# Layer 2's attention from turned scores with the minimum folded in, and a last feed-forward with two quarters in flight

## The chip, the cores and the metric

One Trainium2 chip; the program runs on 8 of its cores, each with its own share of the batch. The time is device microseconds of the slowest core. The kernel before takes 563.05 us, the median of 3 runs (561.61 to 563.59). TensorE, VectorE (DVE in the rows), ScalarE (ACT), GpSimd (POOL) and SyncE (SP, which here only issues DMAs) each run a list of instructions in order; semaphores tie them together.

## The reference

Two layers on `x` of 32 x 256 x 256 (batch, tokens, features), 16 heads of 16 features. Layer 1: `tgt + self_attn(LN(tgt), mask) + memory @ Wg.T + bg`, then a feed-forward of 1024 with relu. Layer 2: self attention that is causal and lets a router drop blocks of 64 tokens, then cross attention to `memory`, then a feed-forward. The parts that matter here:

```python
# layer 1
score = jnp.einsum('bshd,bthd->bhst', q, k) / math.sqrt(HD)
score = score + (1.0 - mask[:, None, :, :]) * -1000000000.0
p = jax.nn.softmax(score, axis=-1)
# layer 2, self attention: the router looks at batch 0's keys alone
keep0 = jax.nn.sigmoid(r[0, :, 0]) > 0.5
scores = jnp.where(allowed_pos[None, None], scores, NEG)
scores = jnp.where(causal[None, None], -jnp.inf, scores)
p = jax.nn.softmax(scores, axis=-1)
# layer 2, cross attention
scores = jnp.einsum('bhqd,bhkd->bhqk', q, k) / jnp.sqrt(jnp.float32(Dh))
p = jax.nn.softmax(scores, axis=-1)
out = jnp.einsum('bhqk,bhkd->bhqd', p, v)
```

## The kernel before

Each core holds five batches: batch 0, which every core computes as far as the router needs it, and its four own. `ATTENTIONS` lists 13 attentions (kind, batch): five of layer 1 (kind 0), then four self attentions (kind 1) and four cross attentions (kind 2) of layer 2, mixed: (1,1) (1,2) (1,3) (2,1) (1,4) (2,2) (2,3) (2,4). I count them from 0, so layer 2 is attentions 5 to 12. A slot is one head; 208 heads make 208 slots, and every engine runs the same list slot by slot, each step `lag` slots behind its head: minimum 0, `exps` 1, `turn` 2, `high` and `low` 3, products 4, sums 5. Among the heads stand pieces, put into slots by `schedule` and `OFFSETS`: the layer norm, transposes, q, k and v of the attention to come ("build"), and the output product and the feed-forward of the one that is past.

Values that need more precision than one pass of TensorE gives are kept in parts: q and k as three bf16 parts (six products stacked in 96 rows of `QS` and `KS`, one matmul each for 128 queries), the probabilities as fp16 high and low half (`PH`, `PL`), weights and activations of 256x256 products as high and low (`XH`, `XL`), three matmuls for one.

One head: `scores` (line 901) makes 256 x 256 negated scores in PSUM (`SC`). `minimum` takes the row minimum on VectorE, for kinds 0 and 1 together with the mask's addition and into SBUF (`PR`, line 673), for kind 2 alone (line 667). `exps` (line 554) makes two exponentials on ScalarE, into `PR`, with the minimum as bias. `turn` (line 912) transposes `PR` on TensorE into `PT` in PSUM, four blocks, three for kind 1. `high` (line 541) copies `PT` to `PH` on ScalarE, `low_half` (line 693) makes `PL` = `PT` - `PH` on VectorE, and `products` (line 928) multiplies both by `V`; a column of ones in `V` gives the sum. `PT` has two buffers, `PH` and `PL` three. Every fourth head `sums` adds up the parts of four heads, and GpSimd scales them (line 505).

SyncE runs one list, `plan`, sorted by slot. A half attention (8 heads) needs 12 DMAs (lines 409 and 410) that copy `parts` into `QS` and `KS`, after GpSimd has made the last part (lines 477 and 479). The ring of `QS` and `KS` holds three halves. Loads of inputs and the stores of the output stand in the same list.

A feed-forward goes by four quarters: `up` (12 matmuls, lines 870 to 872) into bank 1, relu on ScalarE into `hf` (line 595), high half on ScalarE (line 601), low half on GpSimd (line 493), `down` (12 matmuls) into bank 0; then VectorE adds the result to `X` (line 761).

Of the kernel before, what the change touches and what calls it, by code (L numbers as in the profile page):

```python
# [7 lines left out]
BF16 = mybir.dt.bfloat16  # L8
# [26 lines left out]
BLOCKED = 1e30  # L35
FUTURE = 3e38
# [29 lines left out]
EXP_LAG, TURN_LAG, SPLIT_LAG, AV_LAG, OUT_LAG = 1, 2, 3, 4, 5  # L66
RING_P, RING_T = 3, 3
GROUP = 4
NG = H // GROUP

# [4 lines left out]
HEADS = H * len(ATTENTIONS)  # L75

# [27 lines left out]
ROUTER = ("rsums", "rkeys", "rmeans", "rhidden", "rscores", "rmask")  # L104


def schedule():
# [12 lines left out]
    for g, (a, b) in enumerate(ATTENTIONS):  # L120
# [24 lines left out]
        if a != 1:  # L145
            n = 1 if a == 0 else 4
            add(end, "ffn0" if a == 0 else "ffn1", b, (o["stats1"], f"stats{n}"), (o["norm1"], f"norm{n}"),
                (o["tr1"], f"tr{n}"), (o["up0"], "up0"), (o["up1"], "up1"), (o["down0"], "down0"),
                (o["down0"] + 1, f"row{n}"), (o["up2"], "up2"), (o["down1"], "down1"), (o["up3"], "up3"),
                (o["down2"], "down2"), (o["down3"], "down3"))  # L150
# [7 lines left out]
LAST_SLOT = max(HEADS + OUT_LAG, PIECES[-1][0] + 1)  # L158
# [13 lines left out]
BANK_OF = {"tr0": 2, "tr2": 2, "tr3": 2, "qk0": 2, "qk1": 2, "v": 2, "router": 2,  # L172
# [6 lines left out]
def bank_of(name, stage):  # L179
    if name == "trc":  # L180
        return 0 if stage == "ffn0" else 2
    return BANK_OF.get(name)


def uses():
    banks = [[], [], []]
    for _, name, stage, b in PIECES:
        use = BEGINS.get(name, name)
        bank = bank_of(use, stage)
        if bank is not None and (use, stage, b) not in banks[bank]:  # L190
            banks[bank].append((use, stage, b))
# [13 lines left out]
def program(nc, x, ctx_in, mask, weights, small, rows, rw1, out):  # L205
    with ExitStack() as stack:
# [18 lines left out]
        QS = [sb(f"QS{r}", [ROWS, HH, S], BF16) for r in range(3)]  # L225
        KS = [sb(f"KS{r}", [ROWS, HH, S], BF16) for r in range(3)]
# [15 lines left out]
        nmax = sb("nmax", [P, RING_P, TT])  # L242
        PH = [sb(f"PH{n}", [P, KC * TT, P], FP16) for n in range(RING_T)]
# [37 lines left out]
        AV = ps("AV", [P, TT * GROUP, VC])  # L281
# [7 lines left out]
        def block_of(kc, qt):  # L289

            return qt if kc == 0 else KC * TT - 1 - qt
# [9 lines left out]

        def ring(g, c):
# [6 lines left out]
        def use_of(name, stage_name, b):  # L309
            bank = bank_of(name, stage_name)  # L310
# [15 lines left out]
        def bank(name, stage_name):  # L326
            return T[bank_of(name, stage_name)]
# [34 lines left out]
        def stream(first_steps, last_steps, piece):  # L362

            for slot in range(FIRST_SLOT, LAST_SLOT + 1):
                for step, lag in first_steps:
                    if 0 <= slot - lag < HEADS:
                        step(slot - lag)
                for name, stage_name, b in pieces_at(slot):
                    piece(name, stage_name, b)
                for step, lag in last_steps:  # L370
                    if 0 <= slot - lag < HEADS:
                        step(slot - lag)
# [5 lines left out]
        def _(sp):  # L378
# [21 lines left out]
            def stack_half(g, c):  # L400

                sp.wait_ge(sem("qk_low"), 2 * g + c + 1)
                half = 2 * g + c - 3
                if half >= 0:
                    sp.wait_ge(sem("scores_done"), HH * (half + 1))
                r = ring(g, c)
                for slot, (pq, pk) in enumerate(zip(QSLOTS, KSLOTS)):
                    at = slice(slot * HD, (slot + 1) * HD)
                    sp.dma_start(QS[r][at, :, :], parts[c][:, pq, 0, :]).then_inc(sem(f"stack{r}"), 16)
                    sp.dma_start(KS[r][at, :, :], parts[c][:, pk, 1, :]).then_inc(sem(f"stack{r}"), 16)  # L410

            def store(b):
# [12 lines left out]
            plan += [(slot + 1, stack_half, (AT[int(k[5]), b], int(name[2]))) for slot, name, k, b in PIECES  # L425
                     if name in ("qk0", "qk1")]
# [676 lines left out]
```

## Time and profile before

| what | value |
|---|---|
| median of 3 runs | 563.05 us (561.61 to 563.59) |
| profiled execution's own time | 561.02 us |
| its span, slowest core (1) | 559.2 us |
| spans of the 8 cores | 551.7 to 559.2 us |
| granted clock of TensorE, cores | 0.905 to 0.923 |
| TensorE matmul busy | 457.5 us (82%), 4598 instructions |
| TensorE weight load busy | 424.2 us (76%) |
| VectorE busy | 439.6 us (79%), 1319 |
| ScalarE busy | 385.7 us (69%), 888 |
| GpSimd busy | 199.6 us (36%), 251 |

The span is the time from the first to the last instruction of a core. Busy times are those of one profiled execution on the slowest core. TensorE's matmuls overlap, so its busy share is an upper bound; where a matmul starts is read from rows in order of time. Layer 2's heads begin at 254.7 us, and the last head's minimum at 513.8 us. The stretches in the rows below are cut at the first minimum of an attention: attention 7 is 323.8 to 350.3 us, attention 10 is 411.9 to 446.9 us.

### The profile page before, as it was taken

The numbers are of one execution on the slowest core, as the hardware profiler recorded it, in microseconds if no ns is written. First come the engines' busy times: TensorE is split into PE (matmuls) and PEld (weight loads), VectorE is DVE, ScalarE is ACT, GpSimd is POOL, SyncE is SP. The second block draws the span as 40 slices with busy tenths as digits, with TensorE's granted clock in tenths as the row PEclk, the third lists the DMA queues.
The fourth block names the chain that finished last, engine by engine and source line by source line (L and its number), as shares of the span: only waits on it lengthen the run. The fifth ranks groups of instructions, "written<-read, shape, count | busy, mean of one in ns | idle before, by whom it ended". The sixth has DMA issues, their size and how long they took to land.

```text
span 559.2 us, 13278 instructions; the slowest of 8 cores (551.7 to 559.2 us)
## 1 busy us (share of the span) xinstructions
PE 457.5 (82%) x4598; PEld 424.2 (76%) x4598; DVE 439.6 (79%) x1319; ACT 385.7 (69%) x888; POOL 199.6 (36%) x251
## 2 busy tenths in 40 slices
PE   3869779799699799799799777887799797888756
PEld 3758669698698698798689676866689686878756
DVE  3679998868889978978878999899877989587220
ACT  3339787588477678677577888787687787877322
POOL 2343412443533434424444233323344223403213
PEclk9969678799889979989989897899899989998959
DMA  6589851311130310310300313040402213000000
GB/s 184 150 148 207 159 126 39 102 33 28 45 99 12 81 45 4 80 52 9 88 20 25 106 30 90 26 109 19 115 2 76 77 36 81 1 21 1 20 0 19
DMA packets 56001, 35.88 MB, mean 64 GB/s; under 512 B 6016, under 2 KB 52096, under 8 KB 55936
## 3 DMA queue, kind: packets, MB, share of 16 engines
q1 hardware_dynamic: 51760, 27.44, 19.9%
q10 hardware_dynamic: 4176, 7.60, 5.5%
q8 instruction: 37, 0.61, 0.5%
q14 instruction: 28, 0.23, 0.1%
HBM read 13.53 MB, written 1.05 MB: 26 GB/s over the span
## 4 chain that ended last, share of the span: by engine, by line
PE 48%; DVE 27%; ACT 10%; issue 9%; POOL 4%; DMA 1%; POOLq 0%; DVEq 0%; ACTq 0%; SPq 0%; PEldq 0%
PE T L870 9%; PE PT L912 9%; PE T L872 8%; PE T L871 8%; DVE PL L693 6%; PE SC L901 4%; DVE xhat L720 4%; DVE PR L673 4%; PE AV L928 3%; PE T L952 3%; ACT hf L595 3%; DVE bn L704 2%; ACT PR L554 2%; DVE nmax L667 2%; PE T L850 2%
## 5 line engine op out<-in xcount | busy, mean ns | idle before, releaser
L541 ACT ACTIVATE PH<-PT 128x512 f16<-128x512 f32 (+1 forms) x208 | 117.0, 562 | 47.8 <-PE PT L912 46.6
L693 DVE TENSOR_TENSOR PL<-PT,PH 128x512 f16<-128x512 f32 (+1 forms) x208 | 133.9, 644 | 14.6 <-ACT PH L541 14.5
L912 PE MATMUL PT<-ident,PR 128*128 128x128 f32 x768 | 131.8, 295 | 13.3 <-DVE PL L693 10.3
L554 ACT ACTIVATE PR<-PR,nmax 128x256 f32<-128x256 f32 (+1 forms) x288 | 123.2, 480 | 8.4 <-DVE nmax L673 7.7
L912 PEld LDWEIGHTS PT<-ident,PR 128*128 128x128 f32 x768 | 97.2, 153 | 23.3 <-issue 19.4
L901 PE MATMUL SC<-KS,QS 96*128 96x256 bf16 (+1 forms) x416 | 82.6, 283 | 9.8 <-ACT PR L554 4.8
L928 PE MATMUL AV<-V,PH 128*128 128x49 bf16 x768 | 71.6, 191 | 10.8 <-DVE osum L686 10.7
L870 PE MATMUL T<-XH,WH 128*128 128x256 f32 x232 | 77.4, 334 | 3.7 <-DVE XL L726 1.7
L493 POOL TENSOR_TENSOR hl<-hf,hh 128x512 fp32r<-128x512 f32 x36 | 46.3, 1286 | 78.4 <-ACT hh L601 78.4
L928 PEld LDWEIGHTS AV<-V,PH 128*128 128x128 f16 x768 | 61.1, 101 | 13.7 <-DVE osum L686 13.5
L871 PE MATMUL T<-XL,WH 128*128 128x256 f32 x232 | 70.5, 304 | 0.0
L872 PE MATMUL T<-XH,WL 128*128 128x256 f32 x232 | 70.2, 302 | 0.0
L928 PE MATMUL AV<-V,PL 128*128 128x49 bf16 x768 | 70.0, 188 | 0.0
L673 DVE CUSTOM_DVE_ANT_0 PR<-SC,mask_add 128x256 f32<-128x256 f32 x160 | 60.7, 416 | 11.7 <-PE SC L901 9.6
L870 PEld LDWEIGHTS T<-XH,WH 128*128 128x128 f32 x232 | 49.8, 215 | 8.2 <-ACT hf L595 3.5
L928 PEld LDWEIGHTS AV<-V,PL 128*128 128x128 f16 x768 | 53.1, 101 | 3.7
L554 ACT ACTIVATE PR<-SC,nmax 128x256 f32<-128x256 f32 x128 | 54.0, 483 | 1.4 <-DVE nmax L667 1.4
L477 POOL CAST parts<-rest 128x512 bf16<-128x512 f32 x26 | 16.8, 645 | 106.1 <-DVE rest L750 106.1
L566 ACT ACTIVATE XH<-T 128x512 fp32r<-128x512 f32 x36 | 21.4, 595 | 46.4 <-PE T L952 46.4
L952 PE MATMUL T<-ident,xhat 128*128 128x128 f32 x92 | 18.0, 327 | 42.5 <-DVE xhat L720 41.3
L667 DVE TENSOR_REDUCE nmax<-SC 128x2 f32<-128x512 f32 x64 | 43.7, 683 | 9.4 <-PE SC L901 8.8
L871 PEld LDWEIGHTS T<-XL,WH 128*128 128x128 f32 x232 | 49.8, 215 | 0.1
(127 smaller groups left out, 1106.8 us busy)
## 6 DMA issues: line engine op xcount, KB each, us to landing
QS<-parts SPq DMA_DIRECT2D x156, 64.0 KB, 2.8
KS<-parts SPq DMA_DIRECT2D x156, 64.0 KB, 2.8
X<-weights ACTq DMA_DIRECT2D x17, 256.0 KB, 4.4
ctx_tok<-ctx_in SPq DMA_DIRECT2D x9, 256.0 KB, 3.0
spare<-weights ACTq DMA_DIRECT2D x6, 256.0 KB, 4.8
hf<-weights ACTq DMA_DIRECT2D x6, 256.0 KB, 4.2
X<-x SPq DMA_DIRECT2D x5, 256.0 KB, 5.6
mask_add<-mask SPq DMA_DIRECT2D x5, 256.0 KB, 2.7
```

The source lines that it names most:

```text
L493: pool.tensor_tensor(hl[n % 2][:, :, :], hf[:, :, :], hh[n % 2][:, :, :], ALU.subtract).then_inc(sem("h_low"), 1)
L541: act.activation(PH[j % RING_T][:, blocks(a), :], PT[j % 2][:, blocks(a), :], ACT.Copy).then_inc(sem("p_high"), 1)
L554: ins = act.activation(probs, scored, ACT.Exp, bias=nmax[:, j % RING_P, qt:qt + 1], scale=-1.0)
L667: dve.tensor_reduce(nmax[:, j % RING_P, :], SC[j % 2][:, :, :], axis=AX.X, op=ALU.min).then_inc(sem("min_done"), 1)
L673: ins = dve.tensor_tensor_reduce(out=PR[:, j % RING_P, qt, 0:n], in0=SC[j % 2][:, qt, 0:n], in1=added[:, qt, 0:n], scale=1.0, scalar=3.4e3 ...
L693: dve.tensor_tensor(PL[j % RING_T][:, at, :], PT[j % 2][:, at, :], PH[j % RING_T][:, at, :], ALU.subtract).then_inc(sem("p_low"), 1)
L870: pe.matmul(out, sh, mh, start=first, stop=False, skip_group_check=not lone)
L871: pe.matmul(out, sh, ml, start=False, stop=False, skip_group_check=not lone)
L872: return pe.matmul(out, sl, mh, start=False, stop=last, skip_group_check=not lone)
L901: ins = pe.matmul(SC[j % 2][:, qt, 0:n], QS[r][:, h8, qt * P:(qt + 1) * P], KS[r][:, h8, 0:n], start=True, stop=True)
L912: ins = pe.transpose(PT[j % 2][:, block_of(kc, qt), :], PR[:, j % RING_P, qt, kc * P:(kc + 1) * P], ident[:, :])
L928: ins = pe.matmul(AV[:, qt * GROUP + h % GROUP, :], half[j % RING_T][:, block_of(kc, qt), :], V[g % 2][:, kc, h, :], start=(kc == 0 and ha ...
```

## The change

Heads of layer 2 ("direct" heads) no longer transpose probabilities. The row minima of four heads are split on GpSimd into three bf16 parts (`min_split`, one slot after the last of the four), transposed on TensorE (`min_turn`, +2), copied by VectorE into `min_rows` (`min_copy`, +3), and put by a DMA of SyncE (`put_min`) as three more rows, 96 to 98, into `QS`; the same rows of `KS` hold -1. A second product of `KS` by `QS` (`scores_turned`, +8), with 99 rows, then gives the transposed scores less the minimum in `PT`. For kind 1 a product of the identity and the transposed mask goes ahead of it. ScalarE makes two exponentials of `PT` (`exps`, +9): one into `PH` (fp16), one into `PR` (SBUF, f32). VectorE makes `PL` = `PR` - `PH` (`low`, +9), products follow at +10, sums and outputs at +11. Kind 1's minimum writes its sum with the mask back into `SC`. Layer 1's heads stay as they were.

The builds of attentions 7 to 12 and the stages behind attentions 5 to 12 move back (mostly by 5 or 6 slots), a half's 12 stacking DMAs are issued over three slots' places in SyncE's list, and wait for turned scores where they waited for scores. The router gets one more piece (three transposes and a copy: the mask turned). In the last feed-forward, `up1` and `up3` use bank 2 and `o_tok` as buffer, the order is up0 up1 up2 down0 up3 down1 down2 down3, and VectorE makes the low halves.

```diff
-EXP_LAG, TURN_LAG, SPLIT_LAG, AV_LAG, OUT_LAG = 1, 2, 3, 4, 5
+LAGS = dict(scores=(0, 0), minimum=(0, 0), exps=(1, 9), turn=(2, 8), high=(3, None), low=(3, 9), products=(4, 10),
+            sums=(5, 11), outputs=(5, 11), min_split=(None, 1), min_turn=(None, 2), min_copy=(None, 3))
...
-BUILD_SHIFT = [8, 0, 0, 2, 0, 0, 0, 0, 0, 0, 0, 0, 0]
-AFTER_SHIFT = [0, 0, 0, 0, 0, 1, 0, 0, 3, 3, 1, 1, 1]
+BUILD_SHIFT = [8, 0, 0, 2, 0, 0, 0, 6, 6, 6, 6, 6, 6]
+AFTER_SHIFT = [0, 0, 0, 0, 0, 6, 6, 6, 6, 6, 6, 6, 6]
...
+LAST = ("ffn1", 4)
+LAST_FFN = dict(up0=12, up1=13, up2=14, down0=15, up3=16, down1=17, down2=18, down3=19)
...
+            def stack_pairs(g, c, first):
+                if first == 0:
+                    sp.wait_ge(sem("qk_low"), 2 * g + c + 1)
+                    half = 2 * g + c - 3
+                    if half >= 0:
+                        last = HH * (half + 1) - 1
+                        sp.wait_ge(sem("turned" if direct(last) else "scores_done"), last + 1)
...
+            def put_min(i):
+                n = i - FIRST_DIRECT // GROUP
+                sp.wait_ge(sem("min_copied"), n + 1)
+                half = i * GROUP // HH
+                r, h8 = half % 3, i * GROUP % HH
+                sp.dma_start(QS[r][ROWS:STACK, h8:h8 + GROUP, :].rearrange("p h (t q) -> p (h t) q", q=P),
+                             min_rows[:, :]).then_inc(sem(f"rows_in{i % 2}"), 16)
...
+                    at = stack_slot(slot, g, c)
+                    plan += [(at + n, stack_pairs, (g, c, 2 * n)) for n in range(3)]
+            plan += [(slot, put_min, (i,)) for slot in range(FIRST_SLOT, LAST_SLOT + 1) for i in batches_at("min_copy", slot)]
...
+            def min_split(j):
+                if j % GROUP != GROUP - 1:
+                    return
...
+                pool.tensor_copy(parted[:, 0, :], low).then_inc(sem("min_steps"), 1)
+                pool.wait_ge(sem("min_steps"), 3 * n + 1)
+                pool.tensor_tensor(min_rest[:, :], low, parted[:, 0, :], ALU.subtract).then_inc(sem("min_steps"), 1)
+                pool.wait_ge(sem("min_steps"), 3 * n + 2)
+                pool.tensor_copy(parted[:, 1, :], min_rest[:, :]).then_inc(sem("min_steps"), 1)
+                pool.wait_ge(sem("min_steps"), 3 * n + 3)
+                pool.tensor_tensor(parted[:, 2, :], min_rest[:, :], parted[:, 1, :],
+                                   ALU.subtract).then_inc(sem("min_split"), 1)
...
             def exps(j):
+                if direct(j):
+                    at = blocks(attention(j)[0])
+                    act.wait_ge(sem("turned"), j + 1)
...
+                    act.activation(PH[j % RING_T][:, at, :], PT[j % 2][:, at, :], ACT.Exp,
+                                   scale=-1.0).then_inc(sem("p_high"), 1)
+                    probs_free(act, j)
+                    act.activation(turned_probs(j), PT[j % 2][:, at, :], ACT.Exp, scale=-1.0).then_inc(sem("exp_done"), 1)
+                    return
...
+            def min_copy(j):
...
+                dve.wait_ge(sem("min_turned"), n + 1)
+                if n:
+                    dve.wait_ge(*min_known(j - GROUP))
+                dve.tensor_copy(min_rows[:, :], min_turned).then_inc(sem("min_copied"), 1)
...
             def low_half(j):
-                a = attention(j)[0]
-                dve.wait_ge(sem("p_high"), j + 1)
-                at = blocks(a)
-                dve.tensor_tensor(PL[j % RING_T][:, at, :], PT[j % 2][:, at, :], PH[j % RING_T][:, at, :],
+                at = blocks(attention(j)[0])
+                if direct(j):
+                    dve.wait_ge(sem("exp_done"), j + 1)
+                    source = turned_probs(j)
+                else:
+                    dve.wait_ge(sem("p_high"), j + 1)
+                    source = PT[j % 2][:, at, :]
+                dve.tensor_tensor(PL[j % RING_T][:, at, :], source, PH[j % RING_T][:, at, :],
                                   ALU.subtract).then_inc(sem("p_low"), 1)
...
+            def scores_turned(j):
+                a = attention(j)[0]
+                r, h8 = j // HH % 3, j % HH
+                if j % GROUP == 0:
+                    pe.wait_ge(*min_known(j))
...
+                turned_free(pe, j)
+                for kc in range(KC):
+                    q0 = P if a == 1 and kc == 1 else 0
+                    n = S - q0
+                    into = PT[j % 2][:, :, :].rearrange("p g q -> p (g q)")[:, kc * S:kc * S + n]
+                    if a == 1:
+                        pe.matmul(into, ident_b[:, :], mask_turned[:, kc * S:kc * S + n], start=True, stop=False)
+                    ins = pe.matmul(into, KS[r][:, h8, kc * P:(kc + 1) * P], QS[r][:, h8, q0:S], start=a != 1, stop=True)
+                ins.then_inc(sem("turned"), 1)
...
+                elif name in ("up0", "up1", "up2", "up3") and is_last(k, b):
+                    n = HIDDEN.index((name, k, b))
+                    dve.wait_ge(sem("h_high"), n + 1)
+                    dve.tensor_tensor(hl[n % 2][:, :, :], hidden(name, k, b)[:, :, :], hh[n % 2][:, :, :],
+                                      ALU.subtract).then_inc(sem("h_low"), 1)
```

## Rows read from the trace of the kernel before

**Rows 1.** TensorE in order of time: start us, us, engine, line, out<-in.
```profile
419.91 0.60 PE L912 MATMUL PT<-ident,PR 128*128 128x128 f32 x4
420.34 0.19 PE L928 MATMUL AV<-V,PH 128*128 128x49 bf16 x1
420.51 0.27 PE L901 MATMUL SC<-KS,QS 96*128 96x256 bf16 x1
```

**Rows 2.** By stretch, busy us (count): PE, PEld, DVE, ACT, POOL; clock, DMA, GB/s.
```profile
323.80:350.30 26.50, 21.76 (x234) 18.79 (x233) 24.54 (x103) 21.84 (x55) 9.04 (x13) 0.87 0.23 61
411.90:446.90 35.00, 30.73 (x349) 28.62 (x348) 28.25 (x58) 26.99 (x63) 14.17 (x17) 1.00 0.23 61
254.70:513.80 259.10, 216.70 (x2391) 198.19 (x2390) 220.00 (x640) 199.18 (x481) 89.44 (x118) 0.95 0.19 50
513.80:526.40 12.60, 11.40 (x124) 10.91 (x122) 4.62 (x10) 7.46 (x17) 5.81 (x6) 1.00 0.00 0
537.50:555.90 18.40, 15.70 (x96) 14.82 (x96) 0.00 (x0) 5.88 (x12) 6.37 (x5) 0.77 0.00 0
```

**Rows 3.** Instructions by shape: count | busy us, mean ns | idle before us.
```profile
L541 ACT ACTIVATE PH<-PT 128x512 f16<-128x512 f32 x144 | 85.8, 596 | 35.7 <-PE PT L912 34.9
L554 ACT ACTIVATE PR<-SC,nmax 128x256 f32<-128x256 f32 x128 | 54.0, 483 | 1.4 <-DVE nmax L667 1.4
L804 DVE COPY X<-keep 128x256 f32<-128x256 f32 x1 | 0.3, 294 | 0.0
```

**Rows 4.** VectorE and GpSimd in order of time, three places of the start.
```profile
33.58 1.68 POOL L479 TENSOR_TENSOR parts<-rest,parts 128x512 bf16<-128x512 f32 x1
33.57 0.68 DVE L652 TENSOR_TENSOR WL<-hf,WH 128x512 fp32r<-128x512 f32 x1
34.24 2.71 DVE L649 SCALAR_TENSOR_TENSOR WL<-X,smalls,WH 128x256 fp32r<-128x256 f32 x2
35.23 1.44 POOL L471 TENSOR_TENSOR X<-X,R 128x512 f32<-128x512 f32 x1
55.26 0.87 DVE L649 SCALAR_TENSOR_TENSOR WL<-X,scaled_gain,WH 128x256 fp32r<-128x256 f32 x2
62.21 1.27 POOL L471 TENSOR_TENSOR X<-X,R 128x512 f32<-128x512 f32 x1
62.38 0.68 DVE L693 TENSOR_TENSOR PL<-PT,PH 128x512 f16<-128x512 f32 x1
62.98 1.05 DVE L652 TENSOR_TENSOR WL<-spare,WH 128x512 fp32r<-128x512 f32 x1
```

**Rows 5.** GpSimd's instructions by line, 254.7 to 526.5 us.
```profile
L493 POOL TENSOR_TENSOR hl<-hf,hh 128x512 fp32r<-128x512 f32 x17 | 21.9, 1286 | 35.8 <-ACT hh L601 35.8
L479 POOL TENSOR_TENSOR parts<-rest,parts 128x512 bf16<-128x512 f32 x14 | 16.3, 1164 | 1.1
```

**Rows 6.** GpSimd's last part, SyncE's DMA issues, and a DMA's us to landing.
```profile
329.93 1.17 POOL L479 TENSOR_TENSOR parts<-rest,parts 128x512 bf16<-128x512 f32 x1
331.13 0.55 SPq L409 DMA_DIRECT2D QS<-parts  x1
...
337.99 0.58 SPq L410 DMA_DIRECT2D KS<-parts  x1
spare<-rw SPq DMA_DIRECT2D x1, 128.0 KB, 2.0
```

**Rows 7.** TensorE in the last feed-forward, in order of time, [idle before <-releaser].
```profile
541.45 0.58 PE L870 MATMUL T<-XH,WH 128*128 128x256 f32 x1 [0.93 <-ACT hf L595]
550.48 0.28 PE L871 MATMUL T<-XL,WH 128*128 128x256 f32 x1
550.60 0.28 PE L872 MATMUL T<-XH,WL 128*128 128x256 f32 x1
551.11 0.38 PE L870 MATMUL T<-WH,hh 128*128 128x256 f32 x1 [0.23 <-POOL hl L493]
554.10 0.39 PE L870 MATMUL T<-WH,hh 128*128 128x256 f32 x1 [1.31 <-POOL hl L493]
```

More of the change, by code:

```diff
@@ L75, with direct, lag, heads_at @@
 HEADS = H * len(ATTENTIONS)
+def direct(j):
+    return ATTENTIONS[j // H][0] > 0
+FIRST_DIRECT = next(j for j in range(HEADS) if direct(j))
+def lag(step, j):
+    return LAGS[step][direct(j)]
+def heads_at(step, slot):
+    return [j for j in range(HEADS) if lag(step, j) is not None and j + lag(step, j) == slot]
+def batches_at(step, slot):
+    return [j // GROUP for j in heads_at(step, slot) if j % GROUP == GROUP - 1]
 FFN_OF = {"ffn0": 0, "ffn1": 1}
@@ L188, in uses @@
         use = BEGINS.get(name, name)
-        bank = bank_of(use, stage)
+        bank = bank_of(use, stage, b)
         if bank is not None and (use, stage, b) not in banks[bank]:
@@ L670, in minimum @@
-                added = (mask_add[b % 2], sparse)[a]
+                if direct(j):
+                    n = (j - FIRST_DIRECT) // GROUP
+                    if j % GROUP == 0 and n >= 2:
+                        dve.wait_ge(sem("min_split"), n - 1)
+                    low = nmin[n % 2][:, j % GROUP, :]
+                    if a == 2:
+                        dve.tensor_reduce(low, SC[j % 2][:, :, :], axis=AX.X, op=ALU.min).then_inc(sem("min_done"), 1)
+                        return
+                    if j % H == 0:
+                        dve.wait_ge(sem("sparse_ready"), TT)
+                    for qt in range(TT):
+                        seen = SC[j % 2][:, qt, 0:P if qt == 0 else S]
+                        ins = dve.tensor_tensor_reduce(
+                            out=seen, in0=seen, in1=sparse[:, qt, 0:P if qt == 0 else S], scale=1.0, scalar=3.4e38,
+                            op0=ALU.add, op1=ALU.min, accum_out=low[:, qt:qt + 1])
+                    ins.then_inc(sem("min_done"), 1)
+                    return
@@ L969, in piece @@
                     kx = (CH, CL) if k == "build2" else (XH[1], XL[1])
[L970 removed]
+                    ins = tokens(bank(name, k, b)[:, half, :], half, f"v{k[5]}", *kx)
                     if last:
@@ L977, in piece @@
                         pe.wait_ge(*freed("trc", k, b))
-                    tokens(bank("out", k)[:, half, :], half, "g0", CH, CL, start=first, stop=False, lone=False)
+                    tokens(bank("out", k, b)[:, half, :], half, "g0", CH, CL, start=first, stop=False, lone=False)
                 elif name == "out":
@@ L1041, in _ @@
                                 piece(name, stage_name, b, half)
-                    elif 0 <= slot - steps[what][1] < HEADS:
-                        steps[what][0](slot - steps[what][1])
+                    else:
+                        for name, step in steps[what]:
+                            for j in heads_at(name, slot):
+                                step(j)
 def kernel(**inputs):
```

245 lines of the change are left out of this document (155 added, 90 removed).

## The prediction

> **What bounds the kernel now.** I read the page's busy shares first: TensorE is busy most, then VectorE and ScalarE, and none is full (the table above). TensorE's share overstates its load, since matmuls overlap: four transposes of 128 columns start 0.43 us before the next product (0.11 each), eight AV products take 0.026 each, and a 128x256 feed-forward matmul starts 0.12 after the last at full clock, though shown as 0.18 to 0.28 long [rows 1, 7]. So I cut the trace at the first minimum of each attention and compared engines stretch by stretch [rows 2]. A slot (one head) takes 26.5/16 = 1.66 us in attention 7 and 2.19 in attention 10, where a feed-forward runs alongside. In attention 7 VectorE is busy 24.54 of 26.50 us (93%): it is the engine with no room. In 10 it is 81%, and TensorE carries the stretch: 16 heads of 0.22 + 0.43 + 0.21 us and some 150 matmuls of 0.12 fill 32 of the 35 us. Over attentions 5 to 12 VectorE is busy 220.0 of 259.1 us and idles 39.1. After the last scores follow 12.6 us of drain, the last output stage, and 18.4 us of the last feed-forward with one engine working at a time.
>
> **ScalarE.** A layer-2 head had two exponentials and a copy, 2 x 0.48 + 0.60 = 1.56 us (cross attention); it has two 128x512 activations now, 1.19. Self attention (128x384) goes the same way with shorter rows [rows 3]. At 0.37 a head 47 us of ScalarE go. It was not the bound (199 of 259.1 us, 77%), so this buys only idle time of VectorE behind it.
>
> **TensorE.** Cross attention: four transposes (0.43) become two bf16 products of 256 columns (2 x 0.108 = 0.22 at the same columns per us), -0.21 x 64 = -13.8 us. Self attention: three transposes (0.32) become two products for the mask and two for the scores, 768 columns, 0.32: nothing. Scores for the minimum stay. 32 small transposes of the minima add 32 x 0.11 = 3.5. Net -10 us, spread over stretches of which only 10 to 12 can use it.
>
> **VectorE, the main term.** Minimum and low half stay, one each per head. The in-place write of the self-attention minimum into PSUM is not shown before; reading PSUM (0.68, low half) and SBUF (0.68, weight split) differ by 5 ns, so I take 0, with 2 us each way over its instructions [rows 4]. 32 copies of 24x128 minima out of PSUM are added: between 0.1 and 0.5 us, nearest the 0.29 of a 128x256 copy with half the columns, so 0.2, or 6.4 us [rows 3].
>
> The low half now reads both inputs from SBUF, where one was PSUM. The trace shows what that means beside GpSimd. At 33.58 a GpSimd subtraction (1.17 alone) runs to 35.26 and another 1.44 to 36.67; the two VectorE instructions of 34.24, both with two SBUF inputs, take 2.71 together, where that pair takes 0.87 elsewhere. At 62.21 GpSimd runs 1.27 us: the low half beside it, with a PSUM input, takes its usual 0.68, and the SBUF one at 62.98 takes 1.05 [rows 4]. So each of the 128 layer-2 low halves waits for whatever GpSimd instruction is running. From 254.7 to 526.5 GpSimd runs 17 of 1.29, 14 of 1.16, 11 of 1.28, 7 of 1.16 and 75 shorter ones (0.22 to 0.72) (two of the nine groups stand in [rows 5]); the sum of their squared durations is 94 us^2, half of it over 271.8 us is 0.17 us for an instruction that starts at any time, x128 = 22 us. Laying the starts of the present low halves over GpSimd's instructions gives 57 of 128 meeting one and 24 us. I take 22. Its bounds are 0 (no lock for this form) and 30 (GpSimd's 128 new small instructions and its own delays added).
>
> The Trainium skill ("SBUF — State Buffer", Who interferes with whom) states that a VectorE instruction with two SBUF inputs contends with a GpSimd instruction that reads SBUF, and that one with at most one SBUF input doesn't. By it the whole 22 us belong in the sum and a PSUM source would bring none; without it, and with only these few rows in another form, they might be 0. The rows above agree with it (1.05 against 0.68), and it speaks against this edit.
>
> Deeper lags move work: of the lows done up to the last scores six leave (-4.1) and one split of a transpose (-0.7). Sum for attentions 5 to 12: 220.0 - 4.8 + 31 x 0.2 + 119/128 x 22 = 241.9 us busy. Idle: attention 7 has 7% with the old ScalarE; with less of it 6%, so 241.9 / 0.94 = 257.3, that is -1.8 us.
>
> **The new loop through SyncE.** Minima of four heads go through GpSimd (four small instructions), a transpose, a copy and a DMA before the first of these heads' turned scores, five slots after the last minimum. The DMA (put_min) stands on SP's in-order queue behind the stacking DMAs. For six builds (first q/k product at slot 104, 120, ... 184) a put_min is due at +2, behind eight stacking DMAs that wait for the product's last part. Before, that part is ready at 331.10 for the product of slot 114, which is slot 116.4, so +2.4; SP issues at 0.626 us each (331.13 to 337.99 for twelve); a landing takes 2.0 (the shortest in the trace, of a larger transfer) [rows 6]. 8 x 0.626 + 2.0 = 7.0 us, 3.7 slots of about 1.9: ready at +6.1, wanted at about +5, as the scores of +5 stand behind the turned scores on TensorE. Loss 1.1 slots, 2 us; 0.7 slots, 1.4 us, at 2.15. Six give 10.5; a part falls into the 6% idle already counted: 7. Bounds 0 and 20. Otherwise copy, issue and landing (about 3 us) just fit the two slots. The second halves' stacking waits for turned scores, but 12 x 0.626 + 2.0 = 9.5 us from +6.3 end at +11.4, before +13: nothing.
>
> **Drain.** Before, from the last scores on: 72 feed-forward matmuls (8.6), 2 turns (0.9), 4 heads' products (0.8), 10.3 us of work in 12.6. After: the feed-forward of the third batch stands wholly behind (96, 11.5), 8 turns (1.7), 10 products (2.1), 15.3; at the same 12.6/10.3, 18.7: +6.1 us. What left the earlier stretch is already out of its sum.
>
> **Last feed-forward.** TensorE idles 0.93 us before 541.45 (one bank, ScalarE's pass), 0.23 before 551.11 and 1.31 before 554.10 (low half on GpSimd, 1.29), each after a matmul shown at least 0.16 longer than the 0.12 from start to start: 1.1 + 0.4 + 1.5 = 3.0 us [rows 7]. With two banks, two buffers, VectorE's 0.69 and the fourth up ahead of the second down, TensorE is fed throughout: -3.0. GpSimd's row addition is then far ahead. The half clock there (0.77 mean over the stretch [rows 2]) stays.
>
> Memsets, the router's three transposes and its copy lie in idle time of the start and of slot 49: nothing; 1 us if not.
>
> **Sum.** -1.8 + 7 + 6.1 - 3.0 = +8.3 us. The profiled execution took 561.0 with a span of 559.2, so 569.3; the median shown is 2.0 above that run, so 571.
>
> **Rivals.**
> (a) Faster, the port is not taken: 241.9 becomes 221.4; TensorE (about 195 of 259 busy) then leaves VectorE 6 to 10% idle: 235.5 to 246, so -13 to -23.6 in place of -1.8; 549.5 to 560, about 555. For: no row shows the half-precision low half with two SBUF inputs. Against: two forms that do so wait.
> (b) Faster, cushion: VectorE idles 3.5% and SP's delays vanish in its lead: 250.7, -8.4, no 7: 571 - 13.6 = 557. For: the 199 us of ScalarE sat in many chains (copy of PT, build parts), lags are longer. Against: 7% idle is the best stretch.
> (c) Slower still, the SyncE loop: the put_min wait costs its full 10.5, the 26 others 0.3 us each as their 3 us do not fit two slots of 1.66 + blocked GpSimd steps, another 8; 571 + 12 = 583. It decides if a landing takes over 2.3 us or the GpSimd steps wait behind low halves. TensorE would show waits on min_rows' DMA, and its clock may fall to the lower level more often, as the mean of 0.77 in the last feed-forward shows it can.
>
> **Chances.** Forecast 0.43 (own range 562 to 580), (a) 0.17, (b) 0.16, (c) 0.20, something else 0.04. A measurement tells about 0.3% (1.7 us). Faster: (a), (b) and a little of the forecast's lower end, 0.36; same 0.08; slower 0.56. Range 550 to 587: (a) nearly whole, and (c) to its middle.
>
> **What would show it.** Low halves (PL<-PR,PH) of layer 2 with a mean near 0.68 + 0.17 (cross) and 0.55 + 0.17 (self), some near 1.9; VectorE at 94% over attentions 6 to 9; waits of TensorE's turned scores for the QS<-min_rows DMA some six times, 2 us and more; the last scores near 514 to 520; 19 us from there to the last transposes of head outputs; 15.4 us for the last feed-forward, without gaps. Low halves that stay at 0.68 make (a) true; VectorE idle of 12% with TensorE waiting for the DMA makes (c) true; an end before 560 with slow low halves, (b).

## The result and the profile after

The changed kernel takes 627.1 us (median of 4 runs, 624.8 to 629.6) beside 563.1 for the kernel before: 1.1155 times its time [1.1112, 1.1199], so it is slower by 64 us. The forecast was 571 with a range of 550 to 587. It had the side of the outcome right and the size wrong by a factor of eight. Some executions of any of these kernels are slower, with the cores of one die at a lower granted clock; times and ratios here are of the others alone.

First the page of the changed kernel, profiled at 629.6 us on core 6: busy us of each engine, with its share of the span and its instructions, the clock that TensorE was granted by slice in tenths, and the chain that ended last, by engine and by line.

```profile
span 627.7 us, 13135 instructions; the slowest of 8 cores (614.7 to 627.7 us)
PE 492.5 (78%) x4569; PEld 437.6 (70%) x4569; DVE 469.7 (75%) x1358; ACT 352.6 (56%) x761; POOL 242.6 (39%) x376
...
PEclk9869678787788688898987677876789857798888
...
PE 48%; DVE 15%; SPq 12%; issue 7%; DMA 7%; POOL 6%; ACT 4%; DVEq 0%; ACTq 0%; POOLq 0%; PEldq 0%
```

Every engine's share fell except GpSimd's. TensorE shows more busy time with fewer matmuls: it ran at a lower granted clock, where each is longer. SyncE's queue (SPq) has 12% of the chain.

The stretches of layer 2, cut at the first minimum of an attention (attentions 7 and 10, then 5 to 12 together), with columns as in [rows 2]:

```profile
342.40:380.10 37.70, 26.23 (x256) 21.64 (x256) 27.71 (x108) 17.32 (x41) 14.92 (x30) 0.77 0.17 44
458.20:500.20 42.00, 35.14 (x354) 31.01 (x354) 32.35 (x63) 25.57 (x55) 20.71 (x34) 0.92 0.17 47
268.60:576.10 307.50, 230.90 (x2284) 193.06 (x2281) 234.75 (x660) 158.43 (x339) 131.85 (x238) 0.82 0.17 43
```

Attentions 5 to 12 take 307.5 us where they took 259.1 (307.0 on core 1): 48 of the 68 us between the two spans (627.7 and 559.2) are here, and 14 lie ahead of layer 2, where core 1 of the same execution loses 1.1. VectorE is busy 14.8 us longer, but it idles 72.8 us instead of 39.1, although ScalarE has 41 us less to do. So a wait has been added. The waits (engine, line, waited for: total us, times, longest us) name it:

```profile
ACT PH L663 <- PE PT L1084: 85.6, 43, 6.4
PE PT L1083 <- DMA QS<-min_rows: 25.4, 7, 5.5
PE PT L1084 <- DMA QS<-min_rows: 17.6, 5, 5.1
```

TensorE waits 12 times, 43.0 us in all (42.8 to 45.2 on the eight cores), before the turned scores for the minima to land, and ScalarE stands behind it. No row shows such a wait for the other 20 groups of four heads.

### The profile page after: what moved, and what is told of

It is laid out like the page before. It is cut to its first block, busy times and chain, and to the rows that moved or that the text cites. A ratio compares the mean times of both kernels' runs of the same rounds, so it can differ in the third digit from the quotient of the medians.

```text
span 627.7 us, 13135 instructions; the slowest of 8 cores (614.7 to 627.7 us)
## 1 busy us (share of the span) xinstructions
PE 492.5 (78%) x4569; PEld 437.6 (70%) x4569; DVE 469.7 (75%) x1358; ACT 352.6 (56%) x761; POOL 242.6 (39%) x376
## 3 DMA queue, kind: packets, MB, share of 16 engines
q1 hardware_dynamic: 52624, 27.64, 18.4%
## 4 chain that ended last, share of the span: by engine, by line
PE 48%; DVE 15%; SPq 12%; issue 7%; DMA 7%; POOL 6%; ACT 4%; DVEq 0%; ACTq 0%; POOLq 0%; PEldq 0%
PE T L1022 9%; PE T L1023 8%; PE T L1024 8%; SPq L484 6%; SPq L483 6%; PE PT L1064 5%; PE SC L1053 4%; PE AV L1116 4%; DMA QS<-min_rows 4%; PE T L1140 4%; DVE xhat L865 3%; PE PT L1084 3%; DVE PL L838 3%; POOL parts L574 2%; DVE PR L805 2%
## 5 line engine op out<-in xcount | busy, mean ns | idle before, releaser
L663 ACT ACTIVATE PH<-PT 128x512 f16<-128x512 f32 (+1 forms) x128 | 69.7, 545 | 86.0 <-PE PT L1084 85.6
L838 DVE TENSOR_TENSOR PL<-PR,PH 128x512 f16<-128x512 f32 (+1 forms) x128 | 92.6, 723 | 18.3 <-ACT PR L666 18.0
L671 ACT ACTIVATE PR<-PR,nmax 128x256 f32<-128x256 f32 x160 | 72.1, 501 | 4.4 <-DVE nmax L805 4.1
L805 DVE CUSTOM_DVE_ANT_0 PR<-SC,mask_add 128x256 f32<-128x256 f32 x160 | 60.8, 418 | 17.9 <-PE SC L1053 15.9
L1084 PE MATMUL PT<-QS,KS 99*128 99x256 bf16 (+1 forms) x256 | 59.8, 303 | 17.9 <-DMA QS<-min_rows 17.6
L666 ACT ACTIVATE PR<-PT 128x512 f32<-128x512 f32 (+1 forms) x128 | 70.4, 550 | 0.0
L1064 PE MATMUL PT<-ident,PR 128*128 128x128 f32 x320 | 59.9, 321 | 2.5 <-DVE PL L838 2.2
L654 ACT ACTIVATE PH<-PT 128x512 f16<-128x512 f32 x80 | 47.3, 591 | 24.8 <-PE PT L1064 24.6
L838 DVE TENSOR_TENSOR PL<-PT,PH 128x512 f16<-128x512 f32 x80 | 54.9, 686 | 4.2 <-ACT PH L654 4.2
L796 DVE CUSTOM_DVE_ANT_0 SC<-SC,sparse 128x128 f32<-128x128 f32 (+1 forms) x128 | 42.8, 373 | 20.3 <-PE SC L1053 20.2
L790 DVE TENSOR_REDUCE nmin<-SC 128x2 f32<-128x512 f32 x64 | 43.4, 678 | 18.5 <-PE SC L1053 18.3
```

The lines of the kernel that those rows point to most:

```text
L663: act.activation(PH[j % RING_T][:, at, :], PT[j % 2][:, at, :], ACT.Exp, scale=-1.0).then_inc(sem("p_high"), 1)
L666: act.activation(turned_probs(j), PT[j % 2][:, at, :], ACT.Exp, scale=-1.0).then_inc(sem("exp_done"), 1)
L671: ins = act.activation(probs, probs, ACT.Exp, bias=nmax[:, j % RING_P, qt:qt + 1], scale=-1.0)
L805: ins = dve.tensor_tensor_reduce(out=PR[:, j % RING_P, qt, :], in0=SC[j % 2][:, qt, :], in1=mask_add[b % 2][:, qt, :], scale=1.0, scalar=3 ...
L838: dve.tensor_tensor(PL[j % RING_T][:, at, :], source, PH[j % RING_T][:, at, :], ALU.subtract).then_inc(sem("p_low"), 1)
L1064: ins = pe.transpose(PT[j % 2][:, block_of(0, kc, qt), :], PR[:, j % RING_P, qt, kc * P:(kc + 1) * P], ident[:, :])
```

## Where the wait comes from

SyncE's queue between 341 and 350 us, attention 6 to 7 on core 6 (start us, us; a first stacking DMA stands ahead of these rows, and the rows left out are seven more at the same pitch):

```profile
341.51 0.59 SPq L484 DMA_DIRECT2D KS<-parts  x1
342.14 0.60 SPq L483 DMA_DIRECT2D QS<-parts  x1
...
347.29 0.60 SPq L483 DMA_DIRECT2D QS<-parts  x1
347.93 0.60 SPq L484 DMA_DIRECT2D KS<-parts  x1
348.57 0.75 SPq L498 DMA_DIRECT2D QS<-min_rows  x1
```

The chain of waits from 342 to 381 us, attention 7 (first which share of it each line has, then pieces in order of time):

```profile
by line: SPq L484 18.5%; SPq L483 16.8%; DMA QS<-min_rows 10.0%; issue 6.0%; PE PT L1083 6.0%; PE T L1140 5.1%; PE PT L1084 5.0%; PE SC L1053 4.5%; PE T L1022 4.4%; PE T L1023 4.1%; PE T L1024 4.0%; PE AV L1116 3.9%; POOL parts L574 3.5%; D
348.57 1.96 DMA QS<-min_rows
...
364.25 0.61 SPq L483
...
368.76 0.60 SPq L484
369.41 1.95 DMA QS<-min_rows
371.41 0.39 PE PT L1083
```

This is the geometry of rival (c): a small transfer on an in-order queue behind transfers that are needed later. Eight (first half) or twelve (second half) of them go at 0.64 us each, the queue's own pitch, and the minima's 1.95 us of landing come on top. They hold the chain for 35% of this stretch (L484 and L483), the landing for another 10%. The landing and the pitch of the DMAs are near the forecast (2.0 and 0.626); what it costs is not.

TensorE afterwards (core 6, [idle before <-releaser]):

```profile
371.41 0.39 PE L1083 MATMUL PT<-mask_turned,ident_b 128*128 128x256 bf16 x1 [4.71 <-DMA QS<-min_rows]
...
373.02 0.41 PE L1024 MATMUL T<-CH,WL 128*128 128x256 f32 x1
373.24 0.41 PE L1022 MATMUL T<-CH,WH 128*128 128x256 f32 x1
```

It waits 4.71 us, and its 128x256 matmuls then start 0.22 us apart (373.02 to 373.24) where they started 0.12 apart before [rows 7]: half of the full clock, after the idle time. The mean clock of attention 7 is 0.77; of attention 10, where a feed-forward runs alongside, it is 0.92, and it was 1.00 [rows 2].

## The experiments

Each is the changed kernel, or the kernel before, with one part altered. Ratios are to the kernel before, measured on the same chip at the same time.

**Whose is the 64 us? The minima's DMA on another queue.**

```diff
-            plan += [(slot, put_min, (i,)) for slot in ... for i in batches_at("min_copy", slot)]   # SyncE
+            def put_min(j):                                                                          # ScalarE
+                act.wait_ge(sem("min_copied"), n + 1)
+                act.dma_start(QS[r][ROWS:STACK, h8:h8 + GROUP, :]..., min_rows[:, :])...
+            stream([("high", high), ("exps", exps)], [("min_copy", put_min)], piece)
```

> The changed kernel with one edit: the DMA that puts four heads' minima into QS is issued by ScalarE, at the end of the same slot, and no longer stands behind the stacking DMAs in SyncE's list. Theory Q (SyncE's queue): the changed kernel lost its time because eight to twelve stacking DMAs of 0.63 us stand ahead of that DMA; TensorE's 43 us of waits for it fall below 10 us, its clock no longer halves after them, and 627 us becomes 570 to 580. Rival L (the loop is too short by itself: split on GpSimd, transpose, copy, issue, landing): the waits only spread out, over 25 us of them stay, and the time stays above 600. Rival P (the low halves' waits for GpSimd carry the loss): no change beyond 5 us.

585.4 us, 1.0397 [1.0367, 1.0427]: 41.6 us less, and still 5 above the range that was expected. The first two rows are the waits for the minima that are left on core 1, and the third is one that layer 2 did not have:

```profile
PE PT L1094 <- DMA QS<-min_rows: 1.5, 2, 0.9
PE PT L1095 <- DMA QS<-min_rows: 1.1, 1, 1.1
PE SC L1064 <- DMA KS<-parts: 12.6, 7, 5.3
```

One wait of the third row, the 5.3 us, is at the start, where the kernel before has its only one (2.8). The other six, 7.3 us, stand at the ends of attentions 6 to 11: TensorE waits there for the stacked q and k of the attention to come. Those DMAs now wait for turned scores, eight slots later than scores, which is the likely reason; no run separates it.

**Or is the loop itself too long for two slots? No DMA and no wait at all.**

```diff
-            plan += [(slot, put_min, (i,)) ...]
...
-                if j % GROUP == 0:
-                    pe.wait_ge(*min_known(j))
...
+                dve.memset(QS[r][ROWS:STACK, :, :], 0.0)     # once, at the start
...
-                                   scale=-1.0)     # both exponentials
+                                   scale=0.0)
```

> The changed kernel without that DMA and without TensorE's wait for it: the three rows are set once, and the exponentials have scale 0, so the probabilities are not the reference's; split, transpose and copy of the minima stay. It is the floor for any repair of the loop. Theory Q: within 5 us of the kernel that issues the DMA from ScalarE. Rival L: at least 15 us below it. What stays above 563 us is the price of the rest (low halves' waits for GpSimd, drain, router piece): by my prediction's other terms some 10 us, so 570 to 575.

This kernel leaves the minimum out of the probabilities. 585.4 us, 1.0396 [1.0352, 1.044], the same as with the DMA on ScalarE, and 10 more than the 570 to 575 expected. So issue, landing and the wait for them fit in their slots once they are off SyncE's queue; only the place in that queue cost anything. Rival (c)'s second term (26 more waits of 0.3 us, 8 us) is not there. What GpSimd's four steps, the transpose and the copy cost is not shown, as both kernels keep them: with the DMA on ScalarE, TensorE waits for the split 9 times in layer 2, 7.2 us.

**The place in the queue, with the DMA left on SyncE.** The stacking DMAs are spread over six slots, two at a time, each pair behind any `put_min` that is due, instead of four at a time over three slots.

```diff
-                for slot in range(first, first + 2):
+                for slot in range(first, first + 1):
...
-                    plan += [(at + n, stack_pairs, (g, c, 2 * n)) for n in range(3)]
+                    plan += [(at + n + 0.5, stack_pairs, (g, c, n)) for n in range(6)]
```

> The changed kernel with the minima's DMA still on SyncE, but the twelve stacking DMAs spread over six slots of its list in place of three, each behind the minima's DMA of the same slot. Theory Q: at the six first halves two stand ahead of it in place of eight, at the second halves six in place of twelve; TensorE's 43 us of waits for it fall to about a third and some 25 us of the 41.7 come back: 595 to 605. Rival: what counts is another engine's queue or the number of DMAs in flight, and the time stays above 615.

590.6 us, 1.0484 [1.0436, 1.0532]: 36.5 us less than the changed kernel, more than the 25 expected. Its waits on core 3:

```profile
PE PT L1083 <- DMA QS<-min_rows: 2.8, 4, 0.8
PE PT L1084 <- DMA QS<-min_rows: 1.1, 2, 0.5
PE SC L1053 <- DMA KS<-parts: 26.6, 7, 8.7
```

An order of issue alone was worth most of the loss. The three kernels together show the cause: same engine and other order, other engine, no DMA. The order has its own price: the stacked halves land later, and TensorE waits for them 17.9 us in layer 2 (six of the seven; the 8.7 is at the start), where it was 7.3 with the DMA on ScalarE.

**What the port costs: the low half reads PSUM again.** On top of the kernel without the DMA.

```diff
-                    source = turned_probs(j)
+                    source = PT[j % 2][:, at, :]
...
-                eng.wait_ge(*((sem("exp_done"), j - 1) if direct(j - 2) else low_done(j - 2)))
+                eng.wait_ge(*low_done(j - 2))
...
-                                  ALU.subtract)
+                                  ALU.min if direct(j) else ALU.subtract)
```

> The kernel without the minima's DMA, and VectorE's low half of layer 2 reads PT in PSUM in place of PR in SBUF (a minimum of the two inputs in place of a difference, so the values are not the reference's); PT then comes free after the low half. Theory P: the low halves fall from 0.78 to 0.68 (cross) and from 0.67 to 0.55 us (self), and the time falls by 8 to 13 us against the kernel without the DMA, nearly the whole 13.5 us that they are longer. Rival H (hidden): VectorE has that much idle time, the low halves get shorter and the time falls by less than 3 us.

This kernel takes the smaller of the two inputs in place of their difference, and `PT` comes free later, after the low half. 580.5 us, 1.0309 [1.0276, 1.0342], 4.9 us less than its base, between the two values expected; the two intervals are 0.001 apart, so the size is rough. The shapes of the low half, count | busy us, mean ns | idle before: two rows of the changed kernel, then two of this one.

```profile
L838 DVE TENSOR_TENSOR PL<-PR,PH 128x512 f16<-128x512 f32 x64 | 49.8, 778 | 12.9 <-ACT PR L666 12.8
L838 DVE TENSOR_TENSOR PL<-PR,PH 128x384 f16<-128x384 f32 x64 | 42.7, 668 | 5.4 <-ACT PR L666 5.2
```

```profile
L835 DVE TENSOR_TENSOR PL<-PT,PH 128x512 f16<-128x512 f32 x144 | 98.3, 683 | 20.2 <-ACT PR L665 14.6 <-ACT PH L653 5.5
L835 DVE TENSOR_TENSOR PL<-PT,PH 128x384 f16<-128x384 f32 x64 | 35.0, 546 | 5.9 <-ACT PR L665 5.9
```

With two SBUF inputs the instruction is 0.09 to 0.12 us longer on average, 13.5 us over 128 of them, and with a PSUM input that is gone. The Trainium skill ("SBUF — State Buffer", Who interferes with whom) says that this form contends with a GpSimd instruction that reads SBUF and that one with at most one SBUF input doesn't; the runs agree (778 against 683 ns, 668 against 546). But freeing 13.5 us of VectorE gave 4.9 us of time.

**The last feed-forward alone, in the kernel before.**

```diff
+LAST_FFN = dict(up0=12, up1=13, up2=14, down0=15, up3=16, down1=17, down2=18, down3=19)
...
+    if name in ("up1", "up3") and is_last(stage, b):
+        return 2
...
+                elif name in ("up0", "up1", "up2", "up3") and is_last(k, b):      # VectorE's low half
```

> The kernel before with the changed last feed-forward alone (two banks and buffers, the new order, low halves on VectorE). Theory T: TensorE's three pauses there go, 3.0 us by my sum, 3.9 by the changed kernel's trace: 559 to 560 us. Rival: the output stage ahead or the half clock takes it back, 562 to 563.

559.6 us, 0.9935 [0.9912, 0.9958]: 3.5 us faster than before. In the changed kernel the last feed-forward went from 18.4 to 14.5 us, by 3.9.

**The router's transposes alone, in the kernel before.**

```diff
-ROUTER = ("rsums", "rkeys", "rmeans", "rhidden", "rscores", "rmask")
+ROUTER = ("rsums", "rkeys", "rmeans", "rhidden", "rscores", "rmask", "rturn")
...
+                elif name == "rturn" and first:
...
+                    pe.wait_ge(sem("sparse_ready"), TT)
...
+                        ins = pe.transpose(flat[:, n * P:(n + 1) * P], sparse[:, qt, kc * P:(kc + 1) * P], ident[:, :])
```

> The kernel before with the router's new piece alone: three transposes of the mask on TensorE in the slot after the mask is made, a copy on ScalarE, and the next build's transposes one slot later. Theory R: TensorE, in order, waits there for VectorE's eight mask instructions, which it did not do before, and attention 3 takes 4 to 5 us longer, as in the changed kernel (49.2 against 45.1 us): 566.5 to 568. Rival: attention 3 grew from something else of the change (the memsets, GpSimd's extra copy), and this is within 1 us of the kernel before.

569.7 us, 1.0112 [1.008, 1.0144]: three transposes of 0.1 us and one copy cost 6.3 us. Attention 3 alone went from 45.1 to 50.7 us on core 1. The transposes stand on TensorE's in-order queue one slot behind `rmask`, and VectorE's mask work takes longer than that. The changed kernel shows the wait (core 1, 165 to 220 us):

```profile
PE T L1225 <- DVE sparse L970: 1.6, 1, 1.6
```

1.6 us is not 6.3. `rturn` also keeps PSUM bank 2 and one more slot of the build's order ("turned_at"), so that what follows in attention 3 starts later; which part is whose was not separated.

**The same piece, given late.** The DMA on ScalarE as above, and `rturn` at slot 59, where the mask has long been made.

```diff
+            add(59, "route", 0, (0, "rturn"))
```

> The kernel that issues the minima's DMA from ScalarE, with the router's new piece moved from slot 49 to slot 59, where the mask has long been made. Theory R: attention 3 is back at 45 us and the time falls by 4 to 5 us, from 585 to 580 or 581. Rival: less than 1 us.

580.1 us, 1.0302 [1.026, 1.0345], 5.3 us less than with the DMA on ScalarE alone; attention 3 is back at 45.4 us. Both directions agree: 5 to 6 us.

**The minimum of self attention not written into PSUM.**

```diff
+                    dve.wait_ge(sem("min_done"), j if j == FIRST_DIRECT else j - 1)
...
-                            out=seen, in0=seen, ...
+                            out=mask_add[j % 2][:, qt, 0:P if qt == 0 else S], in0=seen, ...
```

> The last kernel, with self attention's minimum writing its sum with the mask to SBUF (the masks' buffers, not read any more) and not back into PSUM. Theory W: the write into PSUM costs VectorE 0.04 us in the 256-column instruction and 0.05 in each of the two reads of the accumulator, 0.15 us a head, 9.5 us of its time over 64 heads; VectorE is the bound in attentions 6, 7 and 9, so 5 to 8 us come back: 573 to 576. Rival: it is hidden as half the low halves' wait was, 2 us or less, 578 or more.

578.2 us, 1.0268 [1.0213, 1.0322]: 1.9 us less than its base, inside the two intervals, so it may be nothing. Its instructions did change. Changed kernel, then this one:

```profile
L796 DVE CUSTOM_DVE_ANT_0 SC<-SC,sparse 128x256 f32<-128x256 f32 x64 | 29.4, 459 | 0.0
L796 DVE DVE_READ_ACCUMULATOR2_ANT nmin<- 128x1 f32 x128 | 17.4, 136 | 0.0
```

```profile
L809 DVE CUSTOM_DVE_ANT_0 mask_add<-SC,sparse 128x256 f32<-128x256 f32 x64 | 26.5, 413 | 0.0
L809 DVE DVE_READ_ACCUMULATOR2_ANT nmin<- 128x1 f32 x128 | 9.9, 77 | 0.0
```

**Is it the clock? TensorE kept busier.** Each turned product made three times.

```diff
+                    for _ in range(2):
+                        pe.matmul(into, KS[r][:, h8, kc * P:(kc + 1) * P], QS[r][:, h8, q0:S], start=True, stop=True)
```

> The kernel with the DMA from ScalarE and the late router piece, and each turned product made three times into the same place, so that only the last counts: 0.43 us more of TensorE in a cross-attention head, 0.32 in a self-attention head at full clock. The granted clock is 0.76 to 0.78 in attentions 7, 8, 9 and 11 there, and 0.87 to 0.95 before. Theory C (the low clock is part of the 17 us that remain): TensorE's pauses get shorter, the clock rises above 0.9 in these stretches, and the time falls by 3 us or more. Rival V (VectorE is the bound there, at 87 to 96% busy): the time stays within 2 us or rises, whatever the clock does.

588.7 us, 1.0477 [1.0431, 1.0524]: some 9 us slower than its base at a higher clock. Core 6, attentions 7, 10 and 5 to 12, of the base and then of this kernel:

```profile
322.50:353.90 31.40, 24.93 (x258) 20.65 (x256) 27.77 (x107) 17.19 (x40) 14.48 (x29) 0.78 0.23 56
416.70:455.80 39.10, 35.05 (x354) 30.88 (x354) 31.89 (x62) 25.65 (x55) 20.72 (x34) 0.92 0.20 52
254.90:523.30 268.40, 218.88 (x2284) 182.81 (x2282) 232.81 (x660) 158.55 (x339) 130.86 (x238) 0.88 0.19 49
```

```profile
323.00:352.20 29.20, 24.78 (x322) 22.11 (x320) 27.46 (x107) 17.38 (x40) 14.79 (x29) 1.00 0.27 66
414.20:457.00 42.80, 41.17 (x422) 36.93 (x422) 31.78 (x62) 26.04 (x55) 20.32 (x34) 0.93 0.18 46
252.60:526.70 274.10, 244.10 (x2764) 215.19 (x2762) 232.96 (x660) 160.65 (x339) 129.45 (x238) 0.96 0.19 48
```

The clock rose from 0.88 to 0.96, back to the 0.95 of [rows 2], and the stretch got 5.7 us longer, 3.7 of it in attention 10, where TensorE was the engine with no room and its clock did not change (0.92, 0.93). But the clock is not worth nothing. Attention 7 went from 0.78 to 1.00 and became 2.2 us shorter, with 64 products more to make; over the eight cores it took 29.3 to 31.5 us in the base, the 29.3 on the one core with a clock of 0.94, and 29.0 to 30.3 here. The run changes TensorE's load and its clock together: it shows that this way of raising the clock does not pay, and that the low clock costs at least some 2 us in attention 7. What it costs in all is not shown.

**The drain: low halves of the third batch's feed-forward on VectorE.**

```diff
+def low_on_vector(stage, b):
+    return (stage, b) in (LAST, ("ffn1", 3))
```

> The same kernel with the low halves of the next to last feed-forward (batch 3, in the drain) on VectorE in place of GpSimd. From the last scores to the end of that feed-forward it takes 24 us, before 12.6, and I had 18.7. Theory D (there a chain of one quarter after another is the bound: product, relu, copy, low half on GpSimd at 1.29 us with waits of VectorE's low halves behind it, product): four times 0.6 us and the blocked low halves come back, 2.5 to 4 us: 576 to 577.5. Rival: the heads' own chain (turned scores, exponentials, low half, products) is the bound and nothing moves, within 1 us.

579.5 us, 1.0322 [1.0285, 1.0358], no change from its base; the drain takes 24.4 us, where it took 23.7 to 24.0.

**The same in the kernel before, with the last feed-forward.**

> The kernel before with the new last feed-forward, and the low halves of the next to last one on VectorE too. There the stretch after the last scores takes 12.6 us with TensorE at work for 10.3 of them. Theory D: the pauses for the low half shrink there too, 1 to 1.5 us: 558 to 558.5. Rival: TensorE's other work covers it, 559.6 as without.

554.8 us, 0.9878 [0.9846, 0.9911]. This beats both kernels: 6.6 us faster than the 561.4 of the kernel before beside it, of which some 3.5 are the last feed-forward, and the rest is more than the 1 to 1.5 expected. The drain went from 12.6 to 10.5 us. A shorter low half counts there and not in the changed kernel. The likely reason, which no run shows, is that the last heads' own products are interleaved with that feed-forward in the changed kernel.

## Why the prediction was wrong, step by step

What the 64 us are made of, by the runs: SyncE's queue 41.6; the router's transposes 5.3; the rest, 16 to 17, is what the kernel with both removed still loses. On core 1 that rest is 11 us in attentions 5 to 12 (270.1 us for 259.1), most of it in attention 7 (31.0 for 26.5) and attention 10 (38.8 for 35.0), and from the last minimum to the end 51.0 to 51.7 us for 45.4, in which the drain loses 11 and the last feed-forward gains 4.

**The new loop through SyncE: the step that failed.** "7, bounds 0 and 20" stands where 41.6 was measured. The mechanism and both durations held (0.64 a DMA, 1.95 landing), and three choices made from them did not:
- The second halves' stacking: "nothing". Six waits, 15.3 of the 43.0 us, came from it. The estimate let twelve DMAs begin at +6.3 and end at +11.4, before +13, 6.7 slots later. In the build whose first q/k product is at slot 104 they begin, on core 1, at +6.6 (325.95 us) and the minima land 9.65 us later, as forecast, but TensorE stands at the turned scores at +12, 7.1 us after the start: 5.4 slots of 1.3 us. The slack was counted in slots of 1.9 us, and the slots between two waits are shorter.
- "Loss 1.1 slots, 2 us", the excess over the slack. The six waits of the first halves are 27.7 us on core 6, and all twelve 3.6 us on average (43.0 in 12), up to 5.5. For the product of slot 120 (the rows above) the last part is ready at 364.23 and TensorE stands at the turned scores at 366.70, at +4 and not +5: 2.5 us, where +2.4 to +5 was 4.9 at 1.9 us a slot. The eight DMAs and the landing take 7.2, so it waits 4.7.
- "A part falls into the 6% idle already counted". Little did: 43.0 us of waits, 41.6 us of time. The lengths of the attentions show it: on core 1, 6 to 11 take 7.5 to 9.6 us more each than before, and with the DMA elsewhere 0 to 4 more.

Rival (c) named the place, the waits and the falling clock, and gave 583, 44 below the result, by the same sizes. It was "decided" if a landing took over 2.3 us: it took 1.95 and the loss came anyway. The second condition, GpSimd's steps waiting, was not it either: TensorE waits for the split 4.0 us in the changed kernel and 7.2 with the DMA on ScalarE. A wait that neither the forecast nor a rival names is the one for the stacked halves (7.3 us in layer 2 with the DMA on ScalarE).

**The router's transposes: "nothing, 1 us if not".** 5 to 6. The step looked at the idle time of the engines at slot 49, and neither at TensorE's wait for VectorE's mask (1.6 us) nor at the bank and the slot that the piece takes from the next build.

**VectorE's low halves: 22 us.** The instructions got 13.5 us longer and all the added time was 4.9. The price of a lock came from the chance to meet a running GpSimd instruction, as if each would wait for the whole rest of it; the average was 0.105 us and not 0.17. And it was counted at nearly full value in a stretch in which VectorE idles 36.7 of 270.1 us even with the loop mended. The port is taken, so (a) fell as stated (0.68 did not stay).

**The minimum written into PSUM: 0 with 2 either way.** Busy time grew by 10 us: 459 ns for 419 and 286 for 281, and an accumulator read of 136 ns for 82, 128 times. The bound was too tight, since the nearest rows only read PSUM. Of time it cost 1.9 or less.

**The copy, 0.2:** 0.202 x 32. **ScalarE, 47 us less:** 33 (352.6 for 385.7). By the means of the instructions a head did get that much shorter: 0.36 in cross attention (599 and 605 ns for 2 x 483 and 596) and 0.41 in self attention (490 and 494 for 503, 400 and 487). But before, the two exponentials of a head overlapped (128 of 483 ns are 54.0 us busy), so the sum of means overstates what was there to take; that covers part of the gap. As it was worth only idle time, this changed nothing.

**Attentions 5 to 12, 257.3 without the loop:** 270.1 on core 1, 268.4 on core 6. VectorE's busy time (233.4) is below the forecast of 241.9, but it is not 94% busy throughout. Attentions 9 and 10 of the kernel with both parts moved, core 1:

```profile
385.00:417.50 32.50, 24.56 (x258) 19.21 (x258) 31.24 (x115) 18.47 (x40) 15.93 (x33) 0.77 0.29 64
417.50:456.30 38.80, 34.73 (x354) 30.72 (x354) 31.86 (x62) 25.91 (x55) 20.67 (x34) 0.93 0.21 52
```

96% in attention 9 and 82% in attention 10, which is 3.8 us longer than before at 0.93 of the clock for 1.00. The forecast had TensorE lighter there and so the attention shorter. Two things stand against that. The later slots of the pieces moved work in: 144 products of 256 columns from the builds and feed-forwards start in attention 10, where 120 did, 2.9 us more at 0.12, and the forecast takes off 3.4 for the turns of its 16 heads (0.21 each). And the clock is at its lower level (0.50) for the first 5 us, which at 1.00 would be an estimated 2.4 us less. The second is not a matter of the attention ahead: in the busier kernel the clock was 0.99 over attention 9 and again 0.50 in the first 5 us of attention 10. Neither was taken away by a run.

**Drain: 6.1.** 11 (23.1 us on seven cores and 24.0 on core 6, for 12.6). The work moved as forecast; what was missing is the place of the third batch's norm. In the changed kernel (start us, us, pieces of the chain after the last heads' minima, core 6):

```profile
576.23 0.57 DVE nmin L790
576.80 0.60 DVE PL L838
577.40 0.72 DVE xhat L865 x2
```

TensorE's wait for that norm (start us, us, [idle before <-releaser]), in the changed kernel and then in the kernel before:

```profile
578.17 1.12 PE L1140 MATMUL T<-ident,xhat 128*128 128x128 f32 x4 [3.18 <-DVE xhat L865]
```

```profile
504.87 0.86 PE L952 MATMUL T<-ident,xhat 128*128 128x128 f32 x4 [1.66 <-DVE xhat L720]
```

The norm of the third batch stands behind a minimum and a low half on VectorE, and TensorE waits 3.18 us for it, 2.1 of them after 576.1, where the drain begins. Before, it was transposed 8.9 us ahead of the last minimum (513.8). The drain of the changed kernel in two stretches, columns as in [rows 2]:

```profile
576.10:583.90 7.80, 5.73 (x39) 4.87 (x40) 5.25 (x13) 2.56 (x5) 3.05 (x7) 0.60 0.02 4
583.90:599.30 15.40, 13.92 (x156) 12.88 (x155) 7.14 (x10) 11.72 (x24) 7.67 (x7) 0.98 0.01 2
```

Together 23.2 us, and VectorE's addition that ends the drain starts at 600.16, so 24.0 on this core. The first runs at 0.60 of the clock, where it was 1.00 before from the last minimum on [rows 2]; at full clock its 5.73 busy us would be 3.4, 2.3 less. The 2.1 of waiting and these 2.3 are most of the 5.3 that the forecast of 18.7 lacks. That is read from the trace, and no run took them away; that GpSimd's low halves are not the cause is shown (24.4 us with VectorE in their place).

**Last feed-forward: -3.0.** -3.5 alone, -3.9 in place: right, read from three gaps in [rows 7].

## What to carry to other kernels

A small transfer that closes a loop between engines doesn't belong on an in-order queue behind bulk transfers: count what stands ahead of it and when that may start, at the queue's pitch (here 0.64 us each), and move the bulk behind it or the small one to another queue, which gave back 36.5 and 41.6 of 64 us here. Then ask what the bulk is late for: TensorE waited 17.9 and 7.3 us for it in layer 2. When a forecast finds a new loop just about fitting, count its slack in us and not in slots of mean length: here slots of 1.3 us stood where 1.9 were taken, and waits of 4.7 where 2 were forecast. A piece that costs 0.3 us of an idle engine is not free if it waits or takes a buffer (5 to 6 us here, of which a row shows 1.6 as a wait): name what is queued behind it.

## What was not expected of the hardware

- A fused add-and-minimum that writes its sum into PSUM, instead of SBUF, is longer by 5 to 46 ns, and the accumulator read behind it takes 136 ns for 77 to 82.
- TensorE's clock fell where TensorE had less to do, with or without the long waits. On core 6 attention 7 ran at 0.77 with them and at 0.78 in the kernel with both parts moved, where it ran at 0.93 before. With each turned product made three times it ran at 1.00. It is a cost beside a VectorE that is 88% busy too: 31.4 us at 0.78 and 29.2 at 1.00. In attention 8 the low clock costs less: 31.1 us at 0.78 on core 1, where it took 30.2 at 0.94 before.
